# Two-layer graph attention: batch 0's adjacency by column blocks, sign slots released by L matmuls, heads of two batches in pairs

### What is the reference?

```python
# layer 0; layer 1 is the same with W transposed, no bias, and elu(out) at the end
f = (einsum('bni,oi->bno', x, W) + b).reshape(B, N, H, c)
s_src = einsum('bnhc,hc->bnh', f, a_src)
s_dst = einsum('bnhc,hc->bnh', f, a_dst)
logits = leaky_relu(s_src[:, :, None, :] + s_dst[:, None, :, :], 0.2)
logits = where(adj[..., None] == 1, logits, NEG_INF)
probs = softmax(logits, axis=2)
out = einsum('bijh,bjhc->bihc', probs, f).reshape(B, N, H * c)
x = layernorm(x + out)
```

### What was edited?

1. Batch 0's adjacency is loaded by column blocks, in two transfers per block (runs of 256 int32 in memory, 256 bytes in `stage`). A transposed tile of such a block now fills half of one column block of `M`. Eight of the 16 M jobs of batch 0 are placed in pairs within the first stream; the other eight follow the pairs of slots 0 to 3. For the first 8 slots, VectorE makes L and G of the same slot one after the other, and inserts the last tiles just ahead of the slot that reads them.
2. The load of x of batch 1 waits until 12 adjacency tiles are transposed. The M jobs of batch 1 begin in slot 8 and not in slot 0.
3. ScalarE's sign slot waits for the L matmuls and for VectorE's G of the slot four before it, and no longer for its G matmuls. VectorE's G takes over the wait for those.
4. Where the heads of two batches alternate, the order was up0, down0, up1, down1 and is now up0, up1, down0, down1 (up: layer 0 of the next batch; down: layer 1 of this one).
5. The layer-1 streams of batches 1 to 6 are spread over 14 slots instead of 6, and begin 8 slots earlier relative to their first unit.

The diff:

```diff
--- before.py
+++ after.py
@@ -44,9 +44,9 @@
         if it == 0:
             UNIT += up[:3] + down[:2] + up[3:] + down[2:]
         elif it == B - 2:
-            UNIT += up[:1] + down[:1] + up[1:] + down[1:]
+            UNIT += up[:2] + down[:1] + up[2:] + down[1:]
         else:
-            UNIT += [up[0], down[0], up[1], down[1], up[2], up[3], down[2], down[3]]
+            UNIT += [up[0], up[1], down[0], down[1], up[2], up[3], down[2], down[3]]
     UNIT += [(B - 1, 1, h) for h in range(H)]
     AT = {u: n for n, u in enumerate(UNIT)}
     UNITS = len(UNIT)
@@ -86,8 +86,10 @@
             continue
         if l == 0:
             start, slots = (J * (n0 - 3), 14)
+        elif b == 0 or b == B - 1:
+            start, slots = J * (n0 - 2) + 3, 6
         else:
-            start, slots = J * (n0 - 2) + 3, 6
+            start, slots = J * (n0 - 3) + 3, 14
         span(stream_jobs(s), start, slots, PE_JOBS)
         last = start + slots - 1
         put(PE_JOBS, last + 2, "S", s)
@@ -98,7 +100,7 @@
 
     for b in range(1, B):
         n0 = AT[b, 0, 0]
-        start = J * max(n0 - 8, 0)
+        start = J * max(n0 - 8, 1)
         if b >= 3:
             put(DVE_JOBS, start, "clear", b)
         span([("M", b, t) for t in range(T)], start, min(4 * J, J * n0 - 4 - start), PE_JOBS)
@@ -137,8 +139,16 @@
         jobs.sort(key=lambda job: 0 if job[0] in "MP" else 1 if job[0] in ("lower", "upper") else 2)
 
 
-    ORDER = stream_jobs(0) + [("S", 0)] + [("M", 0, t) for t in range(T)]
+    ORDER = []
+    for i, job in enumerate(stream_jobs(0)):
+        if i % 6 == 5:
+            ORDER += [("M", 0, i // 6 * 2), ("M", 0, i // 6 * 2 + 1)]
+        ORDER.append(job)
+    ORDER.append(("S", 0))
+    EARLY = sum(job[0] == "M" for job in ORDER)
     FIRST_JOBS = len(ORDER)
+    for t in range(EARLY, T):
+        put(PE_JOBS, t // 2 - EARLY // 2, "M", 0, t)
     for slot in range(SLOTS):
         ORDER += PE_JOBS.get(slot, [])
     assert len(ORDER) == len(set(ORDER)) == len(STREAM) * (GROUPS + T + 1) + B * T
@@ -209,6 +219,7 @@
         x_v = x.rearrange("b (j p r) c -> b p j (r c)", p=P, r=2)
         out_v = out.rearrange("b (j p r) c -> b p j (r c)", p=P, r=2)
         adj_v = adj.rearrange("b (i p r) j -> b i p r j", p=P, r=2)
+        adj_cols = adj[0].rearrange("(i p r) (c j) -> c p i r j", p=P, r=2, j=2 * P)
 
         def xbuf(b):
             return X[:, b % 3, :, :].rearrange("p (j r) c -> p j (r c)", r=2)
@@ -268,9 +279,10 @@
                     sp.dma_start(out_v[b], xbuf(b)).then_inc(out_dma[b % 2], 16)
 
                 load_x(0)
-                load_x(1)
                 spread_s(0)
                 spread_s(1)
+                sp.wait_ge(s["mask_transposed"], T - 4)
+                load_x(1)
                 sp.wait_ge(s["const_ready"], 1)
                 load_x(2)
                 for n in range(UNITS):
@@ -342,7 +354,7 @@
                     else:
                         _, b, t = job
                         c = b * GROUPS + t // 2
-                        pe.wait_ge(stage_dma[c % 2], 16 * (c // 2 + 1))
+                        pe.wait_ge(stage_dma[c % 2], 16 * (c // 2 + 1 + min(c // 2 + 1, GROUPS // 2)))
                         for j in range(J):
                             last = pe.transpose(bk[:, j * P // 2:(j + 1) * P // 2].bitcast(F16),
                                                 stage[:, c % 2, t % 2, j * 2 * P:(j + 1) * 2 * P].bitcast(F16),
@@ -463,7 +475,8 @@
                         if p == 0:
                             act.wait_ge(sB_dma[n % 2], 16 * (n // 2 + 1))
                         if slot >= RING:
-                            act.wait_ge(s["pair_done"], slot - RING + 1)
+                            act.wait_ge(s["l_used"], slot - RING + 1)
+                            act.wait_ge(s["g_ready"], slot - RING + 1)
                         for r in range(2):
                             last = act.activation(
                                 L8[:, slot % RING, :].bitcast(I8).rearrange("p (i r) -> p i r", r=2)[:, :, r],
@@ -488,6 +501,11 @@
                     k = b * GROUPS + c
                     if k >= 2:
                         pool.wait_ge(s["mask_transposed"], 2 * (k - 1))
+                    if b == 0:
+                        to = stage[:, k % 2, :, :].rearrange("p h (i r j) -> p (h i) r j", r=2, j=2 * P)
+                        for r in range(2):
+                            pool.dma_start(to[:, :, r, :], adj_cols[c, :, :, r, :]).then_inc(stage_dma[k % 2], 16)
+                        return
                     pool.dma_start(stage[:, k % 2, :, :], adj_v[b, c], max_dma_last_dim=4 * N)\
                         .then_inc(stage_dma[k % 2], 16)
 
@@ -495,17 +513,16 @@
                     pool.wait_ge(s["pmax_ready"], st + 1)
                     pool.partition_all_reduce(dmx[:, :], pm[:, :], P, RMAX).then_inc(s["dmax_ready"], 1)
 
-                load_mask(0, 0)
-                load_mask(0, 1)
-                maximum(0)
-                for c in range(2, GROUPS):
+                for c in range(GROUPS):
+                    if c == EARLY // 2 + 1:
+                        maximum(0)
                     load_mask(0, c)
                 load_mask(1, 0)
                 load_mask(1, 1)
                 for slot in range(SLOTS):
                     for job in POOL_JOBS.get(slot, []):
                         maximum(job[1])
-                    for kind, b, t in [j for j in PE_JOBS.get(slot, []) if j[0] == "M"]:
+                    for kind, b, t in [j for j in PE_JOBS.get(slot, []) if j[0] == "M" and j[1] > 0]:
                         k = b * GROUPS + t // 2 + 2
                         if t % 2 == 1 and k < B * GROUPS:
                             load_mask(k // GROUPS, k % GROUPS)
@@ -549,11 +566,13 @@
                 def insert(b, t):
                     dve.wait_ge(s["mask_transposed"], b * T + t + 1)
                     masks_read()
-                    m = M[:, :, t * P // 2:(t + 1) * P // 2]
-                    new = bank[BANK_OF["M", b, t]][:, :].bitcast(I32).rearrange("p (j w) -> p j w", j=J)
+                    new = bank[BANK_OF["M", b, t]][:, :].bitcast(I32)
                     if b == 0:
-                        dve.tensor_scalar(m, new, bit_word(b), None, ALU.bitwise_and).then_inc(s["mask_ready"], 1)
+                        dve.tensor_scalar(M[:, t // 2, t % 2 * 512:(t % 2 + 1) * 512], new, bit_word(b), None,
+                                          ALU.bitwise_and).then_inc(s["mask_ready"], 1)
                     else:
+                        m = M[:, :, t * P // 2:(t + 1) * P // 2]
+                        new = new.rearrange("p (j w) -> p j w", j=J)
                         dve.scalar_tensor_tensor(m, new, bit_word(b), m, ALU.bitwise_and, ALU.bitwise_or)\
                             .then_inc(s["mask_ready"], 1)
                     inserted[0] += 1
@@ -719,6 +738,8 @@
                     b = UNIT[slot // J][0]
                     dve.wait_ge(s["l_ready"], slot + 1)
                     dve.wait_ge(s["mask_ready"], inserted[0])
+                    if slot >= RING:
+                        dve.wait_ge(s["pair_done"], slot - RING + 1)
                     dve.scalar_tensor_tensor(G8[:, slot % RING, :], M[:, slot % J, :], bit_word(b),
                                              L8[:, slot % RING, :], ALU.bitwise_and, ALU.bitwise_xor)\
                         .then_inc(s["g_ready"], 1)
@@ -754,18 +775,27 @@
                         elif kind == "norm":
                             layer_norm(*args)
 
-                for t in range(T):
-                    features(0, t)
+                for job in ORDER[:FIRST_JOBS]:
+                    if job[0] == "P":
+                        features(*job[1:])
+                    elif job[0] == "M":
+                        insert(*job[1:])
                 partial_max(0)
                 exponents(0)
                 for i in range(6):
                     split(0, i)
-                for t in range(T):
-                    insert(0, t)
                 for slot in range(SLOTS + 3 * J):
+                    if slot < J:
+                        if 2 * slot >= EARLY:
+                            insert(0, 2 * slot)
+                            insert(0, 2 * slot + 1)
+                        lower_mask(slot)
+                        upper_mask(slot)
+                        side_jobs(slot)
+                        continue
                     if slot < SLOTS:
                         lower_mask(slot)
-                    if 0 < slot <= SLOTS:
+                    if J < slot <= SLOTS:
                         upper_mask(slot - 1)
                     side_jobs(slot)
```

### What did one profiled run look like?

One profiled execution on the slowest core, in us unless ns is written; L12 is line 12 of the kernel. 1 busy time (PEld: TensorE's weight loads), 2 busy tenths in 40 slices (PEclk: granted clock), 3 DMA queues, 4 the chain that ended last, 5 costly groups with the idle time before them and its releaser, 6 DMA issues.

```text
span 2910.9 us, 143649 instructions
## 1 busy us (share of the span) xinstructions
PE 2525.0 (87%) x68140; PEld 2436.8 (84%) x68140; DVE 2331.9 (80%) x3350; ACT 2193.9 (75%) x1411; POOL 56.6 (2%) x92
## 2 busy tenths in 40 slices
PE   4699889978999889998799888998889988898985
PEld 3599889978899789988799878998789988897985
DVE  2578878877888788886898977888778877897886
ACT  1568768767887588875888768887589867996895
POOL 0000000000000000000000000000000000000000
PEclk9799999999999999999999999999899999999997
DMA  5833232003510054101440024300251000110110
GB/s 123 105 39 55 39 54 47 18 17 56 117 40 32 3 99 88 40 18 25 111 61 33 18 46 97 54 32 18 46 111 40 18 18 33 61 47 3 47 47 31
DMA packets 47420, 144.61 MB, mean 50 GB/s; under 512 B 4208, under 2 KB 5872, under 8 KB 38640
## 3 DMA queue, kind: packets, MB, share of 16 engines
q0 software_dynamic: 17408, 33.56, 12.9%
q1 hardware_dynamic: 29424, 101.86, 10.0%
HBM read 218.76 MB, written 17.30 MB: 81 GB/s over the span
## 4 chain that ended last, share of the span: by engine, by line
PE 43%; DVE 27%; ACT 17%; issue 10%; DMA 2%; SPq 0%; DVEq 0%; POOL 0%; ACTq 0%; POOLq 0%
PE bank L361 35%; ACT L L468 13%; DVE G L722 8%; DVE L L714 5%; PE bank L334 5%; DVE st L678 3%; ACT X L437 2%; DVE V L613 1%; PE bank L326 1%; DVE X L705 1%; PE bank L347 1%; DMA stage<-in_adj_dram 1%; DVE FE L607 1%; DVE X L673 1%; DVE F L573 1%
## 5 line engine op out<-in xcount | busy, mean ns | idle before, releaser
L468 ACT ACTIVATE L<-sB,sd 128x2048 int8<-128x2048 f32 x1024 | 1980.1, 1995 | 237.0 <-PE bank L361 198.3
L361 PE MATMUL bank<-V,G 128*128 128x65 f16 x32768 | 1143.3, 195 | 132.9 <-DVE G L722 86.3
L361 PEld LDWEIGHTS bank<-V,G 128*128 128x128 fp8e4 x32768 | 1089.6, 99 | 142.6 <-DVE G L722 91.1
L361 PE MATMUL bank<-V,L 128*128 128x65 f16 x32768 | 1142.9, 195 | 73.9 <-DVE tt L640 37.9
L361 PEld LDWEIGHTS bank<-V,L 128*128 128x128 fp8e4 x32768 | 1102.7, 99 | 97.6 <-issue 82.5
L714 DVE SCALAR_TENSOR_TENSOR L<-L,M 128x1024 int32<-128x1024 int32 x512 | 625.1, 1221 | 356.2 <-ACT L L468 354.8
L722 DVE SCALAR_TENSOR_TENSOR G<-M,L 128x1024 int32<-128x1024 int32 x512 | 624.0, 1219 | 0.0
L334 PE MATMUL bank<-Wx,XT 128*128 128x264 f32 x1024 | 276.7, 408 | 41.2 <-DVE sd L575 27.7
L404 ACT ACTIVATE XT<-bank 128x512 f32<-128x512 f32 x128 | 74.7, 595 | 280.6 <-PE bank L326 280.6
L334 PEld LDWEIGHTS bank<-Wx,XT 128*128 128x128 f32 x1024 | 185.2, 196 | 76.9 <-DVE sd L575 34.7
L607 DVE TENSOR_TENSOR FE<-F,E 128x1040 f32<-128x1040 f32 x128 | 158.4, 1238 | 6.1 <-ACT E L416 3.9
(11 more groups left out here) (65 smaller groups left out, 615.6 us busy)
## 6 DMA issues: line engine op xcount, KB each, us to landing
sB<-s_rows SPq DMA_DIRECT2D x64, 1024.0 KB, 5.0
stage<-in_adj_dram POOLq DMA_DIRECT2D x64, 512.0 KB, 8.7
X<-in_x_dram SPq DMA_DIRECT2D x8, 2048.0 KB, 11.0
out_dram<-X SPq DMA_DIRECT2D x8, 2048.0 KB, 12.2
s_rows<-sT SPq DMA_DIRECT2D x16, 32.0 KB, 2.6
X<-in_L_gnn_W_dram SPq DMA_DIRECT2D x2, 128.0 KB, 2.2
Wx<-in_L_gnn_W_dram SPq DMA_DIRECT2D x2, 128.0 KB, 2.2
bx<-in_L_gnn_b_dram SPq DMA_DIRECT2D x1, 128.0 KB, 3.2
```

What stands on the lines that cost most here:

```text
L361: last = pe.matmul(o, weights(buf, slot, i, r), V[:, n % 2, t, 2 * q + part, :], start=t == 0 and i % PER_BANK == 0 and part == 0, stop=t ...
L468: last = act.activation(L8[:, slot % RING, :].bitcast(I8).rearrange("p (i r) -> p i r", r=2)[:, :, r], sB[:, n % 2, :], ACT.Sign, bias=sd[ ...
```

### How long did it take before?

| what | before |
|---|---|
| median of 3 runs | 2913.46 us (2909.22 to 2925.19) |
| the profiled execution | 2912.82 us |
| its span | 2910.9 us |
| TensorE matmul busy | 2525.0 us (87%) |
| VectorE busy | 2331.9 us (80%) |
| ScalarE busy | 2193.9 us (75%) |
| 50 to 100 us: TensorE busy; granted clock; share of the DMA engines | 18.13 us; 0.62; 0.81 |
| 1234 to 1268 us: TensorE, VectorE, ScalarE busy | 34.00, 26.25, 27.58 us |
| 1336 to 1370 us: TensorE, VectorE, ScalarE busy | 28.39, 19.14, 17.68 us |

### Did it help?

Faster: a run takes 3.5% less time than it did.

| what | before | after |
|---|---|---|
| median | 2911.68 us (4 runs) | 2813.63 us (4 runs, 2808.85 to 2821.35) |
| ratio | | 0.9652, interval [0.9626, 0.9678] |
| the profiled execution | 2912.82 us | 2808.85 us |
| its span | 2910.9 us | 2807.1 us |

A forecast was written before the change was run, and what follows sets the result against it. The prediction took batch 0's adjacency to bound the start and TensorE, with the most work but stalled by crowded layer-1 streams, the steady part. It summed 2913 - 22 - 30 - 10 = 2851 us, range 2800 to 2900 us.

The forecast's parts named there:

- the 62 us of the sum: Whole kernel: the forecast gains of 22 us (start), 30 us (steady part) and 10 us (signs), taken off 2913 us.
- All three terms: Start of batch 0, 22 us; layer-1 streams over 14 slots, 30 us; earlier release of ScalarE's signs, 10 us.
- some 30 us of these 80 back: Steady part: 14 slots per layer-1 stream return some 30 us of TensorE's idle time before projections (41.2) and transposes (38.8).
- the first L near 85 us: Start: the first L, at 107.5 us before, comes near 85 us, set by the longer first stream and the signs behind it.
- a gain of about 22 us: Start: with half of batch 0's adjacency tiles transposed within the first stream, the kernel gains about 22 us.
- priced at 0.95 us each: First stream: it grows by 8 M jobs of about 0.95 us each, from 1.90 us for 16 transposes.
- and not 11 us: Start: the source of the signs lands about 11 us after the sums are copied.
- let the other eight M jobs move for nothing: Start: the other 8 M jobs of batch 0 are moved, not saved; no cost was set for moving them.
- 10 us forecast: Steady part: releasing signs half a slot earlier lets ScalarE run ahead, 10 us of its 198.3 us wait for matmul pairs.
- small runs that cost 25 us a block instead of 9: Batch 0's loads: 256-byte runs and their issuing cost 25 us a block, giving about 2935 us; chance of slower 0.11.
- the 73 ns of the estimate: Batch 0's loads: 73 ns per packet, from the hardware queue's mixed packets, gives 9 us for a block of 2048 packets.

### Why was the prediction right, and where its terms were off?

**The main cause of the measured outcome** is the spreading of the layer-1 streams of batches 1 to 6 over 14 slots instead of 6 (part 5 of the change, which the title does not name). With the streams put back into 6 slots and everything else changed, the kernel took 2889.2 us; with 14 slots it took 2813.6 us. That is 76 us of the 98 us, give or take 12 (ratios 0.9912 and 0.9652 to the kernel before, each timed beside its own run). The other sizes come from ratios in the same way. The earlier release of the signs gave 16 us (without it 2832.5 us, ratio 0.9707) to 23 us (the kernel before with the release alone, ratio 0.9922), and the new start about 13 us (without it 2828.4 us, ratio 0.9696), each of the two known to about 11 us. The three add up to 105 us, near the 101 us that the ratio gives (0.0348 of 2912), so no overlap stands clear of these errors. The new order of the heads alone gave 0.14% with an interval that touches zero; by the tables of the program, it makes the room for the 14 slots.

**The total.** The forecast was 2851 us, in a range of 2800 to 2900 us, and faster. The direction was right and the time was in the range, but the gain of 98 us was over half as large again as the 62 us of the sum. All three terms were off, two of them too small; the time fell into the range, 14 us from its lower end, because the range was wide.

**The step that failed most: "some 30 us of these 80 back".** Jobs of a stream that crowd into few slots stall TensorE, and spreading them removes the stalls: this mechanism was right. The size was not: it measured 76 us. The 80 us were TensorE's idle time before the projections (41.2 us) and before the transposes of features (38.8 us), and were taken as the whole cost of the burst. Putting the 6 slots back raised them by 45.4 us only, but it also raised the idle time before the L matmuls by 20.3 us and TensorE's busy time for the same matmuls by 20.0 us. In one such burst, with the 6 slots back, ScalarE stood 6.49 and 3.73 us before copies of transposes, the signs behind these copies came late, VectorE waited 4.75 us for them, and the granted clock fell to 0.79 on average in a stretch of 8.3 us, where 64 L matmuls took 3.17 instead of 2.17 us. The share of those two lines was forecast too low as well: in the changed kernel the 80.0 us fell to 41.8 us, by 38 us. A better estimate stood in the profile of before: the unit of the burst took 65.3 us while TensorE was busy for 56.9 us. These 8.4 us in each of six rounds, one for each of batches 1 to 6, make 50 us, nearer to the 76 us, though still short of them.

**The start: the first L near 85 us, a gain of about 22 us.** Two errors that partly cancel. The first L came at 72.2 us, earlier than forecast, for two reasons. The eight M jobs within the first stream were priced at 0.95 us each, from 16 transposes of 1.90 us in a stretch of before where the granted clock was 0.52. At the clock of 1.00 of the first stream, 16 transposes took 1.15 us. That stream also began 2.6 us earlier (31.5 and 34.1 us), so the sums were copied at 60.4 us, only 2.6 us later than before and not 7.6 us. And the source of the signs landed 6.3 us after the sums were copied (60.4 to 66.7 us) and not 11 us; in the trace of before an adjacency load (issued at 59.1 us) and the load of x of batch 2 (61.0 us) were under way with it, and it landed 12 us after the copy; now the next adjacency load came at 64.2 us and the x load at 87 us. But of 35 us of lead, 10 us were left four units later, and with the start undone the kernel took about 13 us more. The forecast let the other eight M jobs move for nothing and saw no new wait. In the changed kernel the second half of the last column block took 21 us (90.1 to 111.0 us), since the two waiting loads of x, 2 MB each, were issued just before it, and TensorE stood 11.9 us. Unit 0 took 48.4 us instead of 30.0 us: besides that stall it has the eight moved M jobs, and its signs no longer lie ready. Delaying the x loads until all of batch 0's adjacency was transposed removed the stall and brought unit 0 to 34.5 us, but the kernel still took 2812.2 us: what that stall had cost did not come back at the end.

**The release: 10 us forecast.** It measured 16 us in the changed kernel and 23 us in the kernel before. The reason given held: with the release undone ScalarE waited 134.5 us longer for TensorE, and the kernel took 16 us longer.

**The way to a slower kernel: small runs that cost 25 us a block instead of 9.** It did not come about. The packets of the software queue, nearly all of them 256 bytes in the first 60 us of after, by the DMA view (packets, MB, share of 16 engines' time):

```profile
q0 software_dynamic: 10312, 2.60, 68.6%
```

That is 64 ns for a packet (68.6% of 16 x 60 us, over 10312), near the 73 ns of the estimate. A block of 2048 such packets takes 8.2 us of all 16 engines. The Trainium skill, "DMA: Bandwidth & Descriptors", section "Specifications", asks for 512 bytes or more per transfer for full rate. The trace agrees: 2048 bytes in `stage` took 330 ns before (46.5% of 16 x 110 us, over 2476 packets), 6.2 bytes in a nanosecond, and 256 bytes took 64 ns, 4.0 bytes in a nanosecond. The other traffic differed between the two stretches, so the loss of rate is shown in its direction more than in its size. It was hidden behind the first projections: TensorE's only wait for such a load in the changed kernel is the one of 11.9 us.

### What carries over to other kernels?

Where side jobs share a few banks between the slots of a pipeline, count how many fall into one slot. Price a burst by the length of its whole stretch against the busy time of the limiting engine in it, and not by that engine's idle time before the side jobs: the wait travels through in-order queues and comes out in front of other work. Here that would have given 50 us of the 76 us, and the idle time alone was read as 30 us. An order of units that has no worth of its own can be what makes room for spreading. A head start is worth only what is left of it a few units later: look there for the loads that it makes collide.

### What did the runs show of the hardware?

With the layer-1 streams in 6 slots, the granted clock was 0.79 on average in a single stretch of 8 us in the steady part, so it was partly at the lower of its two levels (1.2 of 2.4 GHz). TensorE had run four matmuls of a projection and four transposes, then stood 2.81 us, then run eight more matmuls of projections. The 64 L matmuls that followed took half as long again (3.17 us, against 2.17 us for 64 at a clock of 1.00). So a part of the cost of a stall shows as busy time. Between the kernels with 6 and with 14 slots this was 20 us over the run, with the same instructions. Not all of the 20 us are the clock's: its mean was 0.965 over 2883.7 us and 0.968 over 2807.1 us, so at most some 11 us (2883.7 x 0.035 less 2807.1 x 0.032) are, and the rest stays open. The same estimate for the kernel before (0.956 over 2910.9 us) and the changed one gives at most 38 us, as much as the 37.2 us by which TensorE's busy time fell.

Casting loads with runs of 256 bytes in the destination took 64 ns of one DMA engine for a packet. Two loads of 2 MB in another queue lengthened the landing of half a block from 5.9 to 18.2 us.
